# Row-sum adds of a cross attention, written as two instructions of 512 columns on VectorE and on GpSimd

### What does this kernel compute?

```python
def reference(x, ctx_1024, ...):
    ...
    x = x + _L0_xattn_ref(_layernorm(x), ctx_1024, ctx_1024, ...)   # first cross attention, 16 heads of 8
    x = x + _L0_ffn_ref(_layernorm(x), ...)
    x = x + _L1_xattn_ref(_layernorm(x), ctx_1024, ...)
    x = x + _L1_ffn_ref(x, ...)
    return x

def _L1_xattn_ref(x, context, ...):
    y = x + parallel_block(x, ...)            # causal self attention and a SwiGLU
    return cross_attention(y, context, ...)

def cross_attention(x, context, gamma, ctx_gamma, W_q, W_kv, W_out):    # HEADS 16, DIM_HEAD 64
    xq = layer_norm(x, gamma)                 # 1024 queries
    c = layer_norm(context, ctx_gamma)        # 6404 keys
    q = (xq @ W_q).reshape(B, N, HEADS, DIM_HEAD).transpose(0, 2, 1, 3) * SCALE
    kv = c @ W_kv
    k, v = (kv[..., :DIM_HEAD], kv[..., DIM_HEAD:])
    sim = jnp.einsum('bhid,bjd->bhij', q, k)
    attn = jax.nn.softmax(sim, axis=-1)
    out = jnp.einsum('bhij,bjd->bhid', attn, v)
    out = out.transpose(0, 2, 1, 3).reshape(B, N, INNER)
    return out @ W_out
```

### Which lines change?

Each `tensor_tensor` of 128x1024 that adds a tile to the running sum, in `add_v` on VectorE (L1104) and in the loop on GpSimd (L1532), becomes two of 128x512, the left half of the columns and the right half, one after the other. The second of the two increments the semaphore. The first add of each head, which takes two tiles of `probs1`, is split too. GpSimd's closing add of `acc_v1` (L1535) stays whole.

```diff
--- before.py
+++ after.py
@@ -1101,7 +1101,10 @@
                 else:
                     dve.wait_ge(sem("c_add_v"), NAV * h + i)
                     first = acc
-                dve.tensor_tensor(acc, first, probs1[(KT * h + kt) % NSLOT1], ALU.add).then_inc(sem("c_add_v"), 1)
+                for f in range(2):
+                    s = slice(f * HALF, (f + 1) * HALF)
+                    last = dve.tensor_tensor(acc[:, s], first[:, s], probs1[(KT * h + kt) % NSLOT1][:, s], ALU.add)
+                last.then_inc(sem("c_add_v"), 1)
 
             def recip1(h, i):
 
@@ -1529,7 +1532,10 @@
                     else:
                         pool.wait_ge(sem("c_add_g"), NAG * h + i)
                         first = acc
-                    pool.tensor_tensor(acc, first, probs1[(KT * h + kt) % NSLOT1], ALU.add).then_inc(sem("c_add_g"), 1)
+                    for f in range(2):
+                        s = slice(f * HALF, (f + 1) * HALF)
+                        last = pool.tensor_tensor(acc[:, s], first[:, s], probs1[(KT * h + kt) % NSLOT1][:, s], ALU.add)
+                    last.then_inc(sem("c_add_g"), 1)
                 pool.wait_ge(sem("c_add_g"), NAG * h + NAG - 1)
                 pool.wait_ge(sem("c_add_v"), NAV * (h + 1))
                 pool.tensor_tensor(acc, acc, acc_v1[h % 2], ALU.add).then_inc(sem("c_add_g"), 1)
```

### What did one profiled run look like?

How to read it: one execution, slowest core, us unless ns; L and a number is a source line. 1 busy time by engine, 2 the same in 40 slices (tenths; PEclk the granted TensorE clock), 3 DMA queues, 4 the chain that set the end, 5 groups by cost and what they waited for, 6 DMA issues and landing times.

```text
span 3758.9 us, 52556 instructions
## 1 busy us (share of the span) xinstructions
PE 3263.3 (87%) x21028; PEld 1051.4 (28%) x21028; DVE 2913.1 (77%) x3116; ACT 1923.6 (51%) x2219; POOL 1646.1 (44%) x783
## 2 busy tenths in 40 slices
PE   7988888888888889977988899888988899889983
PEld 3421111111111534332222232222322233222332
DVE  5489999999995456758788877878788878888646
ACT  4357777777778554423444444444434444344441
POOL 4210000000000307744676676766766676666780
PEclk7589999999999899988999999999999999999996
DMA  1010000000000000000000000000000000000000
GB/s 57 0 37 1 1 1 1 1 1 1 1 1 1 29 7 0 0 12 1 1 1 1 1 1 1 1 1 1 1 1 1 1 1 1 1 1 1 1 1 6
DMA packets 8033, 16.61 MB, mean 4 GB/s; under 512 B 993, under 2 KB 4322, under 8 KB 7682
## 3 DMA queue, kind: packets, MB, share of 16 engines
q1 hardware_dynamic: 7810, 13.49, 1.1%
HBM read 12.97 MB, written 0.52 MB: 4 GB/s over the span
## 4 chain that ended last, share of the span: by engine, by line
PE 57%; DVE 30%; issue 8%; POOL 2%; ACT 2%; DMA 0%; SPq 0%; DVEq 0%; POOLq 0%; ACTq 0%
PE ps_s L379 20%; PE ps_o L379 16%; PE ps_t L379 10%; PE ps_m L379 10%; DVE arena_a L1104 9%; DVE arena_a L1083 7%; DVE mpart L921 6%; DVE mpart L923 2%; DVE recip L1112 1%; POOL arena_a L1532 1%; DVE mx L1017 1%; DVE arena_e L1120 1%; ACT probs L1262 1%; ACT arena_b L1262 1%; DVE arena_b L1009 0%
## 5 line engine op out<-in xcount | busy, mean ns | idle before, releaser
L1083 DVE TENSOR_REDUCE arena_a<-ps_m 128x2 f32<-128x988 f32 x798 | 943.1, 1182 | 364.5 <-PE ps_m L379 364.5
L1532 POOL TENSOR_TENSOR arena_a<-arena_a,probs 128x1024 f32<-128x1024 f32 x256 | 607.9, 2374 | 429.0 <-ACT probs L1403 427.0
L1403 ACT ACTIVATE probs<-ps_s 128x1024 f32<-128x1024 f32 x408 | 405.2, 1022 | 674.8 <-PE ps_s L379 674.8
L1532 POOL TENSOR_TENSOR arena_a<-arena_a 128x1024 f32<-128x1024 f32 x248 | 663.6, 2676 | 124.6 <-ACT arena_a L1403 106.4
L921 DVE TENSOR_REDUCE mpart<-ps_m 128x2 f32<-128x988 f32 x551 | 650.4, 1180 | 71.5 <-PE ps_m L379 35.6
L379 PE MATMUL ps_s<-arena_b,arena_c 64*128 64x512 f16 x4896 | 664.1, 377 | 0.0
L1403 ACT ACTIVATE arena_a<-ps_s 128x1024 f32<-128x1024 f32 x408 | 403.2, 1020 | 413.5 <-PE ps_s L379 413.5
L1262 ACT ACTIVATE probs<-ps_s 128x1024 f32<-128x1024 f32 x408 | 401.7, 1023 | 145.8 <-PE ps_s L379 144.5
L379 PE MATMUL ps_m<-arena_c,arena_b 64*128 64x494 f16 x1596 | 304.0, 378 | 193.9 <-DVE arena_a L1083 193.3
L1262 ACT ACTIVATE arena_b<-ps_s 128x1024 f32<-128x1024 f32 x408 | 400.0, 1021 | 82.6 <-PE ps_s L379 81.7
L923 DVE TENSOR_REDUCE mpart<-ps_t 128x1 f32<-128x494 f32 x553 | 368.7, 667 | 61.5 <-PE ps_m L379 28.8
(11 more groups left out here) (257 smaller groups left out, 3644.3 us busy)
## 6 DMA issues: line engine op xcount, KB each, us to landing
arena_c<-in_ctx_t SPq DMA_DIRECT2D x4, 816.0 KB, 8.3
arena_e<-in_wq_s SPq DMA_DIRECT2D x1, 1024.0 KB, 4.8
arena_d<-in_qw SPq DMA_DIRECT2D x1, 576.0 KB, 5.0
x<-in_x SPq DMA_DIRECT2D x1, 512.0 KB, 4.2
arena_e<-in_wff SPq DMA_DIRECT2D x1, 512.0 KB, 5.8
arena_d<-in_wo_s SPq DMA_DIRECT2D x1, 512.0 KB, 4.3
arena_d<-in_wq_c SPq DMA_DIRECT2D x1, 512.0 KB, 3.4
arena_d<-in_wo_c SPq DMA_DIRECT2D x1, 512.0 KB, 4.3
```

The costliest lines, as they stand in the source:

```text
L1083: dve.tensor_reduce(mpart1[:, h % 2, 2 * p:2 * p + 2], pair1(e)[:, :, 0:MW], AX.X, ALU.max).then_inc(sem("m1_free"), 1)
L1403: act.activation(probs1[n % NSLOT1], ps_s[:, n % 2, :], ACT.Exp).then_inc(sem("p1_exp"), 1)
L1532: pool.tensor_tensor(acc, first, probs1[(KT * h + kt) % NSLOT1], ALU.add).then_inc(sem("c_add_g"), 1)
```

### How fast was the old version?

| | |
|---|---|
| time, median of 3 runs | 3751.28 us (3738.56 to 3751.36) |
| time of the profiled execution | 3760.71 us |
| span of the profiled execution | 3758.9 us |
| busy over the span | TensorE 3263.3 us (87%), VectorE 2913.1 us (77%), ScalarE 1923.6 us (51%), GpSimd 1646.1 us (44%) |
| busy from 2500 to 2800 us, inside the second cross attention | TensorE 267.23, VectorE 241.32, ScalarE 124.50, GpSimd 202.25 of 300 us |
| granted TensorE clock there | 1.00 |

### What did the forecast say?

In the second cross attention neither TensorE nor VectorE was taken to have much room, with VectorE's adds on the path. 3751 + 75 + 8 gave about 3830 us, lowered for slack to 3820, range 3740 to 3890.

### Did it help?

The edit cost 3.1% of the run time.

The kernel with the change takes 3860.82 us (median of 4 runs, 3853.43 to 3871.61) against 3745.12 us before (4 runs): ratio 1.0311, 95% interval 1.0273 to 1.035, that is 116 us slower. (A fourth run brings the median before from 3751.28 to 3745.12 us.) The profiled execution has a span of 3851.6 us, only 92.7 us above the 3758.9 us before, because the profiled execution before had lost time ahead of the changed code: its first changed add starts at 1739.1 us of the span, after the change at 1719.9. From there to the last multiplications of `normalise1` (3659.48 and 3752.10 us) it is 1920.4 us before and 2032.2 after, 111.8 us more.

What follows compares the result with a forecast made beforehand.

Steps and rivals of the forecast that it cites:

- That the halves of the two engines would alternate: Second cross attention: VectorE's and GpSimd's half adds take turns; an add that waited before still pays 2.4 to 2.5 us.
- 140 adds at +0.15 us and 130 at +0.8 us: VectorE's adds at L1104: 140 grow by 0.15 us, 130 let half a GpSimd add in and grow by 0.8: 125 us.
- The second fixed cost of 0.16 us in each add: Each split VectorE add pays a second instruction's fixed cost, 0.16 us (1.38 against 1.22).
- Six tenths of the adds' growth reach the end, 75 us.: About 0.6 of what VectorE's adds gain or lose reaches the kernel's end: 75 us of 125 us.
- Some ten us taken off for slack: Whole kernel: slack may swallow some of the added time, so about 3830 us was lowered to 3820.
- 8 us more in the last head, where GpSimd adds without a pause.: Last head, GpSimd's adds at 2.4 us: some 34 with a second start of about 0.25 us give 8 us more.
- The other way in which it could have gone,: VectorE's second half gets the port at once; 130 adds fall from 2.4 to 1.4 us, saving 78 us; faster had 0.14.

### Why was the prediction right, and which of its terms were off?

**The main cause.** In this kernel VectorE's adds, which read two tiles in SBUF, and GpSimd's adds take turns, one whole instruction at a time. Splitting VectorE's add gives GpSimd a place to come in between the halves. In the kernel with the change, VectorE adds that were through in 1.42 us took 2.66 us, because half a GpSimd add went ahead of their second half. In 232 of the 272 adds a GpSimd instruction began during the first half, and in each of them the second half took at least 1.74 us instead of 0.68; all 272 adds together took 662.7 instead of 537.0 us, and the kernel got 116 us slower (3745.12 to 3860.82 us, ratio 1.0311). The runs that split one engine alone take the change apart: the split on VectorE alone costs 296 us (ratio 1.0796), the split on GpSimd alone saves 83 us (0.978). The two do not add up to the change, since with both split only half a GpSimd add gets in. With nearly all of GpSimd's adds left out, splitting VectorE's adds makes each 0.07 us longer (1.28 instead of 1.21) and the kernel 4.6 us (3602.84 and 3607.44 us, within the scatter), so it is neither the second instruction nor the work that costs, but who is let in between.

The Trainium skill, "SBUF — State Buffer", section "Who interferes with whom", says that a VectorE instruction with two SBUF inputs contends with a GpSimd instruction that reads SBUF. Its section "Summary: rules for kernel authors" adds that the second to issue is blocked until the first finishes. The traces agree: with whole adds on GpSimd and halves on VectorE, VectorE's second half ended 0.55 us after a GpSimd add of 2.35 us that had slipped in.

**Step by step.**

- *That the halves of the two engines would alternate* held. The prediction took it from one place in the trace before, two 64x512 multiplications in a row on VectorE that took 4.19 us instead of 1.38 because a waiting GpSimd add went between them. One case of the new pattern in the old trace is thin ground; the runs that split one engine alone are what confirms it.
- *140 adds at +0.15 us and 130 at +0.8 us, 125 us in all on VectorE.* The first were to be adds that had to wait for GpSimd anyhow, the second adds that got through ahead of it. Measured, add by add: the 157 adds that took 1.6 us or more before grew by 16.1 us (0.10 each), the 115 shorter ones by 109.6 us (0.95 each), 125.7 us in all. The division was of the right kind. The sum came out exact by luck: there were fewer of the short adds than assumed, and each grew by more.
- *The second fixed cost of 0.16 us in each add* was too large: 1.28 us for a pair against 1.21 us for a whole add with GpSimd's adds left out, 0.07 us. It was taken from another instruction, the pair of 64x512.
- *Six tenths of the adds' growth reach the end, 75 us.* This is the step that was mis-sized, and the reason why the time lies 41 us above the 3820 us forecast, though inside the range of 3740 to 3890. (Some ten us taken off for slack went the wrong way too.) The six tenths were the adds' share in the chain that ended last before, some 338 of their 537 us. From the first head's multiplications at the end of the softmax, at 1883.12 us of the span, to those thirteen heads later, at 3553.90 us, a head took 128.5 us; before it took 121.2 us (1892.62 to 3467.68 us, also thirteen). That is 7.4 us more, where its 17 adds grew by 7.9 us. Not all of it is the adds: in six of the thirteen heads TensorE's mean granted clock was 0.96 to 0.99 (before it was 1.00 in all thirteen), and they took 129.3 us on average. In the seven heads at 1.00 a head grew by 6.7 us and its adds by 7.6. So nearly nine tenths reached the end, not six, and about 9 us more went with the lower clock. The share of the old chain was an average of adds that lay on the path and adds that did not. The change made the second kind long enough to join it. In a group of six key tiles that repeats inside a head, TensorE worked straight through the 1.42 us add before; after, it stood waiting for the reduction behind the 2.66 us add. In that group, 1.28 us more of adds gave 1.26 us more of time (13.29 to 14.55 us), at a granted clock of 1.00. So the growth of work that starts off the path was not passed on in the proportion in which the old path contained it.
- *8 us more in the last head, where GpSimd adds without a pause.* Measured 2.1 us: from the one but last to the last pair of multiplications it took 85.07 us before and 87.20 us after. The estimate of 0.25 us for a second start on GpSimd was too large. Four halves in a row took 5.10 us there, two whole adds 4.82 us, so 0.14 us per add. Where VectorE's adds came in between, as for most of that head, two GpSimd adds took 5.66 us before (2.8 us each, not the 2.4 us that the prediction took) and 5.85 after, 0.1 us per add.
- *The other way in which it could have gone,* VectorE's second half running at once after its first, for about 3675 us, did not happen. What the prediction did not ask is which of the two splits does what. An add that took 2.36 us because it waited for a whole GpSimd add does become short when GpSimd's instructions are short and VectorE's stay whole: with the split on GpSimd alone, the median add fell from 2364 to 1281 ns and the kernel took 3661.77 us. The gain and the loss stood in the same diff.

**What the waits are worth in all.** With nearly all of GpSimd's adds left out, the kernel took 3602.84 us, 142 us under the kernel before. Splitting GpSimd's adds alone got 83 us of that without leaving out anything. Of the 128 us that it took off VectorE's adds, 83 us showed at the end (0.65). Why not more is not shown: TensorE had less idle time left to give, busy for 283 of 300 us instead of 269, but with GpSimd's adds left out it was busy for 288, and 142 of the 181.5 us off VectorE's adds came through (0.78).

### What carries over to other kernels?

Where VectorE and GpSimd wait for each other instruction by instruction, try cutting the instructions of the engine that has time to spare, and leave those of the engine on the critical path whole: here each cut was a place where the other engine got in. Splitting GpSimd's adds alone saved 83 us, splitting VectorE's alone cost 296. Before costing a split, find in the timeline what the other engine has waiting at that moment: an add that already waited cost 0.10 us more, one that used to get through first cost 0.95 us more. And a share of the old chain is not the rate at which new time passes through; look whether the longer instruction now makes the next engine wait.

### What did the runs show of the hardware?

- GpSimd and VectorE change places at the boundary of instructions even when the two instructions of one engine are independent and directly follow each other. Both directions are seen: with GpSimd's adds alone split, a VectorE add of 1.1 us ran between two GpSimd halves (3.48 us for the pair instead of about 2.5); with VectorE's alone split, a 2.35 us GpSimd add ran between two VectorE halves. There, a GpSimd add began during VectorE's first half in 104 of 272 pairs, and each time the second half took at least 2.82 us; in the other 168 it took 0.68 or 0.69 us.
- A VectorE instruction that reads PSUM was not held up: in the kernel before, a reduction took its usual 1.19 us in the midst of a GpSimd add that took its usual 2.35 us.
- A second instruction in a row is cheap on both engines: 0.07 us on VectorE for 128x512 float32 with GpSimd's adds left out, about 0.14 us on GpSimd (four halves in 5.10 us, two whole adds in 4.82).
- With the split on VectorE alone, TensorE's mean granted clock was 0.94 of full speed over the stage, against 0.99 before, at 249 instead of 269 busy us of 300. In the slices of 50 us from 2000 us on it was 1.00, 0.93, 0.93 and 0.90. The matmuls of one head kept TensorE busy for 117.4 us at 0.94, against 108.7 us at 1.00 before. What share of the 296 us belongs to the clock was not separated.
